# Causal attention block: mask by a select on GpSimd instead of mask matmuls on TensorE, product with V one step later

**Profiler page.** The page is one execution under the profiler, slowest core; times in us unless marked ns, Lnnn a source line. Parts: engine busy times, 40 slices in busy tenths (PEclk is TensorE's granted clock), DMA queues, the critical chain, the costliest instruction groups (busy, mean ns, idle before and its releaser), DMA issues.

```text
span 3376.8 us, 112957 instructions
## 1 busy us (share of the span) xinstructions
PE 2908.8 (86%) x46420; PEld 1552.1 (46%) x46420; DVE 1438.4 (43%) x5208; ACT 1596.3 (47%) x2211; POOL 956.4 (28%) x721
## 2 busy tenths in 40 slices
PE   7999989359898989898989898898989898989984
PEld 5556656114444444444444444453535353535442
DVE  4666666323343434333333344342434343435222
ACT  2332332026555555555545555555555555555560
POOL 3344333131322323232313131323231313132200
PEclk9999999679999999999989999999999999999997
DMA  2112121132324242323232332324242424242320
GB/s 80 60 52 62 62 62 43 53 88 59 93 66 111 63 100 65 99 71 91 79 84 81 81 94 68 104 64 119 45 119 54 116 50 112 56 112 56 95 70 16
DMA packets 189486, 257.92 MB, mean 76 GB/s; under 512 B 20161, under 2 KB 166721, under 8 KB 179777
## 3 DMA queue, kind: packets, MB, share of 16 engines
q1 hardware_dynamic: 188992, 250.72, 28.4%
HBM read 156.27 MB, written 84.93 MB: 71 GB/s over the span
## 4 chain that ended last, share of the span: by engine, by line
issue 28%; PE 25%; POOL 10%; ACT 6%; DMA 5%; DVE 5%; SPq 1%; DVEq 1%; POOLq 0%; ACTq 0%
PE s_s_tile L177 7%; PE s_o_bank L1199 6%; PE s_post_bank L177 6%; PE s_prep_bank L177 5%; ACT s_probs L1271 4%; POOL s_rest L1323 3%; DMA s_x<-x_mix 3%; POOL s_turned_qk L1317 2%; POOL s_x L1309 2%; POOL s_turned_qk L1318 2%; ACT s_part L1257 1%; DMA s_recip_rows<-recip 1%; ACT s_part L1262 1%; PE s_prep_bank L1114 1%; SPq L1039 1%
## 5 line engine op out<-in xcount | busy, mean ns | idle before, releaser
L1271 ACT ACTIVATE s_probs<-s_s_tile 128x1024 f32<-128x1024 f32 (+3 forms) x1536 | 1158.3, 811 | 788.4 <-PE s_s_tile L177 778.0
L177 PE MATMUL s_s_tile<-s_q_rows,s_k_rows 96*32 96x512 bf16 (+3 forms) x12288 | 806.7, 339 | 172.9 <-ACT s_probs L1271 96.4
L1199 PE MATMUL s_o_bank<-s_probs,s_v 128*32 128x512 f32 (+3 forms) x6144 | 647.1, 496 | 3.9 <-ACT s_probs L1271 3.8
L177 PEld LDWEIGHTS s_s_tile<-s_q_rows,s_k_rows 96*32 96x32 bf16 x12288 | 316.0, 98 | 592.4 <-ACT s_probs L1271 346.8
L177 PE MATMUL s_s_tile<-s_identb,s_mask 128*32 128x128 bf16 x8192 | 433.0, 226 | 7.3 <-issue 7.3
L177 PE MATMUL s_prep_bank<-s_prep_xnT,s_w_qk 128*32 128x512 f32 x2048 | 255.7, 620 | 22.1 <-DVE s_rope L1463 21.4
L388 ACT ACTIVATE t_silu<-t_psG,t_b_ig 128x512 f32<-128x512 f32 x128 | 87.9, 687 | 376.9 <-PE t_psG L319 376.9
L177 PEld LDWEIGHTS s_s_tile<-s_identb,s_mask 128*32 128x32 bf16 x8192 | 235.7, 100 | 45.8 <-issue 27.4
L346 PE MATMUL t_psY<-t_w_so,t_silu 128*128 128x256 f32 x1024 | 241.1, 396 | 0.0
L193 POOL TENSOR_TENSOR s_prep_var_eps<-s_prep_moments,c_eps 128x4 f32<-128x4 f32 x64 | 14.8, 231 | 765.2 <-DVE s_prep_moments L187 765.2
L1450 DVE TENSOR_TENSOR s_x<-s_post_bank,s_x 128x512 f32 (+1 forms) x128 | 88.5, 692 | 331.0 <-PE s_post_bank L177 330.9
(11 more groups left out here) (160 smaller groups left out, 3741.2 us busy)
## 6 DMA issues: line engine op xcount, KB each, us to landing
parts<-s_part SPq DMA_DIRECT2D x192, 256.0 KB, 2.2
s_q_rows<-parts SPq DMA_DIRECT2D x96, 256.0 KB, 5.5
s_q_rows<-parts SPq DMA_DIRECT2D x160, 128.0 KB, 3.4
s_k_rows<-parts SPq DMA_DIRECT2D x48, 384.0 KB, 7.4
t_x<-x SPq DMA_DIRECT2D x32, 512.0 KB, 4.3
x_mix<-t_x_out SPq DMA_DIRECT2D x32, 512.0 KB, 3.2
s_x<-x_mix SPq DMA_DIRECT2D x16, 1024.0 KB, 7.6
s_recip_rows<-recip SPq DMA_DIRECT2D x64, 256.0 KB
```

The source lines that it names most:

```text
L177: last = pe.matmul(out[cols], weights[:, cols], moving, start=start, stop=stop, skip_group_check=True)
L1199: last = pe.matmul(o_bank[n % 2][32 * h:32 * h + 32, off:QC], v[:, col:col + 32], probs[:, s % 2, h, off:QC], start=(kb == 0), stop=(kb >= ...
L1271: act.activation(probs[:, s % 2, 2 * p:2 * p + 2, off:QC], s_tile[p][:, :, off:QC], ACT.Exp, scale=float(HD) ** -0.5).then_inc(exped[p], 1)
```

**Timings so far.**

- time, median of 3 runs: 3382.28 us (3378.18 to 3392.43)
- the profiled execution's own time: 3378.67 us
- its span: 3376.8 us
- PE busy: 2908.8 us (86%), 46420 matmuls
- PE weight loads busy: 1552.1 us (46%)
- DVE busy: 1438.4 us (43%)
- ACT busy: 1596.3 us (47%)
- POOL busy: 956.4 us (28%), 721 instructions
- exponentials (L1271): x1536, 1158.3 us busy
- score matmuls (L177, q_rows and k_rows): x12288, 806.7 us busy
- products with V (L1199): x6144, 647.1 us busy
- mask matmuls (L177, identb and mask): x8192, 433.0 us busy

**Task.**

```python
q = _apply_rope(q, cos, sin)
k = _apply_rope(k, cos, sin)
scale = 1.0 / jnp.sqrt(jnp.float32(HEAD_DIM))
scores = jnp.einsum('bhqd,bhkd->bhqk', q, k) * scale
causal = jnp.tril(jnp.ones((Sv, Sv), dtype=bool))
scores = jnp.where(causal[None, None], scores, -jnp.inf)
attn = jax.nn.softmax(scores, axis=-1)
out = jnp.einsum('bhqk,bhkd->bhqd', attn, v)
```

**Patch.** The mask matmuls go. The score of a diagonal block is exponentiated unmasked, and then GpSimd sets the lower triangle of the 4 heads' probabilities to zero in place, 128 partitions by 4 x 128 values of float32, in one `affine_select`. The product with V of step s moves behind the scores of step s + 2, and waits for the select where there is one. The probabilities get three buffers instead of two; waits on the count `used`, copies of sums and the division in the middle of a sequence are shifted by a step. The bias item of the next and the previous sequence, one GpSimd addition of 128x2048, is cut in four of 128x512 in steps of their own. The bf16 identity and the triangle are no longer built.

```diff
-    8: [("turn", 2)], 9: [("turn", 3)], 10: [("zg", 0)], 11: [("zg", 1), ("bias", 0)], 12: [("zg", 2)],
-    13: [("zg", 3)], 14: [("route", 0)], 15: [("tally", 0)], ...
+    8: [("turn", 2)], 9: [("turn", 3)], 10: [("zg", 0)], 11: [("zg", 1), ("bias", 0)], 12: [("zg", 2), ("bias", 1)],
+    13: [("zg", 3), ("bias", 2)], 14: [("route", 0), ("bias", 3)], 15: [("tally", 0)], ...
...
-    22: [("zg", 0)], 23: [("zg", 1)], 25: [("zg", 2)], 26: [("zg", 3)], 27: [("route", 0)], ...
+    22: [("zg", 0), ("bias", 1)], 23: [("zg", 1), ("bias", 2)], 25: [("zg", 2), ("bias", 3)], ...
...
-COPY_AT = {min(e + 1, TAIL): n for n, e in enumerate(SLOT_END)}
-HALF = {SLOT_END[NSLOTS // 2 - 1] + 4: ("recip", 0), SLOT_END[NSLOTS // 2 - 1] + 8: ("scale", 0)}
+PROBS = 3
+COPY_AT = {min(e + 2, TAIL): n for n, e in enumerate(SLOT_END)}
+HALF = {SLOT_END[NSLOTS // 2 - 1] + 5: ("recip", 0), SLOT_END[NSLOTS // 2 - 1] + 9: ("scale", 0)}
+DIAGONAL = [_s for _s, (_hg, _qc, _kb) in enumerate(SLOT_OF) if _kb >= KQ * _qc]
...
-    probs = m.sb("probs", [P, 2, HG, QC])
+    probs = m.sb("probs", [P, PROBS, HG, QC])
...
                     last = quarters(pe, s_tile[p][:, j, off:QC], k_rows[:, hg % 2, h, kb * P:(kb + 1) * P],
-                                    q_rows[:, hg % 2, h, qc * QC + off:(qc + 1) * QC], True, kb < KQ * qc)
-                    if kb >= KQ * qc:
-                        last = quarters(pe, s_tile[p][:, j, off:off + P], mask[:], identb[:], False, True)
+                                    q_rows[:, hg % 2, h, qc * QC + off:(qc + 1) * QC], True, True)
...
-            for p in range(2):
-                pe.wait_ge(exped[p], b * STEPS + s + 2)
+            if kb >= KQ * qc:
+                pe.wait_ge(masked, b * NDIAG + DIAGONAL.index(s) + 1)
+            else:
+                for p in range(2):
+                    pe.wait_ge(exped[p], b * STEPS + s + 2)
...
-                if b is not None and s < STEPS:
-                    weigh_v(b, s)
+                if b is not None and s > 0:
+                    weigh_v(b, s - 1)
...
+        def cut(b, s):
+            hg, qc, kb = SLOT_OF[s]
+            off = (kb - KQ * qc) * P
+            for p in range(2):
+                pool.wait_ge(exped[p], b * STEPS + s + 2)
+            pool.sem_inc(cut_waited, 1)
+            block_of = probs[:, s % PROBS, :, off:off + P]
+            pool.affine_select(out=block_of, in_=block_of, compare_op=ALU.is_ge, fill=0.0, base=0,
+                               pattern=[[0, HG], [1, P]], channel_multiplier=-1).then_inc(masked, 1)
+
         def iteration(b, p, q):
             for s in range(STEPS + 1):
+                if b is not None and s in DIAGONAL:
+                    cut(b, s)
                 if p is not None:
                     for kind, k in PREP.get(s, ()):
```

More of the change, by code:

```diff
@@ L693 @@
     0: [("stats", 0)], 1: [("stats", 1), ("norm", 0)], 4: [("turn", 0)], 5: [("turn", 1), ("norm", 1)],
-    8: [("turn", 2)], 9: [("turn", 3)], 10: [("zg", 0)], 11: [("zg", 1), ("bias", 0)], 12: [("zg", 2)],
-    13: [("zg", 3)], 14: [("route", 0)], 15: [("tally", 0)], 16: [("gate_exp", 0)], 17: [("weigh", 0)], 18: [("zturn", 0)],
+    8: [("turn", 2)], 9: [("turn", 3)], 10: [("zg", 0)], 11: [("zg", 1), ("bias", 0)], 12: [("zg", 2), ("bias", 1)],
+    13: [("zg", 3), ("bias", 2)], 14: [("route", 0), ("bias", 3)], 15: [("tally", 0)], 16: [("gate_exp", 0)], 17: [("weigh", 0)], 18: [("zturn", 0)],
     19: [("zturn", 1)], 20: [("y", 0)], 21: [("y", 1)], 22: [("y", 2), ("stats", 2)], 23: [("y", 3), ("norm", 2)],
@@ L706 @@
     15: [("turn", 0)], 16: [("turn", 1)], 17: [("norm", 1)], 19: [("turn", 2)], 20: [("turn", 3)], 21: [("bias", 0)],
-    22: [("zg", 0)], 23: [("zg", 1)], 25: [("zg", 2)], 26: [("zg", 3)], 27: [("route", 0)], 29: [("gate_exp", 0)],
+    22: [("zg", 0), ("bias", 1)], 23: [("zg", 1), ("bias", 2)], 25: [("zg", 2), ("bias", 3)], 26: [("zg", 3)], 27: [("route", 0)], 29: [("gate_exp", 0)],
     30: [("weigh", 0)], 33: [("zturn", 0)], 34: [("zturn", 1)], 35: [("y", 0)], 36: [("y", 1)], 38: [("y", 2)],
@@ L718 @@
 HGSTEPS = STEPS // NHG
-COPY_AT = {min(e + 1, TAIL): n for n, e in enumerate(SLOT_END)}
-HALF = {SLOT_END[NSLOTS // 2 - 1] + 4: ("recip", 0), SLOT_END[NSLOTS // 2 - 1] + 8: ("scale", 0)}
+PROBS = 3
+COPY_AT = {min(e + 2, TAIL): n for n, e in enumerate(SLOT_END)}
+HALF = {SLOT_END[NSLOTS // 2 - 1] + 5: ("recip", 0), SLOT_END[NSLOTS // 2 - 1] + 9: ("scale", 0)}
+DIAGONAL = [_s for _s, (_hg, _qc, _kb) in enumerate(SLOT_OF) if _kb >= KQ * _qc]
+NDIAG = len(DIAGONAL)
 DEN = QC // 4
@@ L876, in sequence_programs @@
     cos, sin = m.sb("cos", [P, S]), m.sb("sin", [P, S])
-    identb, mask = m.sb("identb", [P, P], BF16), m.sb("mask", [P, P], BF16)
     q_rows, k_rows = m.sb("q_rows", [n_rows, 2, HG, S], BF16), m.sb("k_rows", [n_rows, 2, HG, S], BF16)
@@ L928, in sequence_programs @@
     exped = [m.sem(f"exped{p}") for p in range(2)]
-    used, copied = m.sem("used"), m.sem("copied")
+    used, copied, masked, cut_waited = m.sem("used"), m.sem("copied"), m.sem("masked"), m.sem("cut_waited")
     checked, rotated = m.sem("checked"), m.sem("rotated")
@@ L985, in rows @@
             if not (isinstance(b, int) and b == 0 and hg == 1):
-                sp.wait_ge(used, b * STEPS + HGSTEPS * (hg - 1) + 2)
+                sp.wait_ge(used, b * STEPS + HGSTEPS * (hg - 1) + PROBS)
             span = slice(hg * HG * S, (hg + 1) * HG * S)
@@ L1001, in first_rows @@
             if not (isinstance(b, int) and b == 0):
-                sp.wait_ge(used, b * STEPS - HGSTEPS + 2)
+                sp.wait_ge(used, b * STEPS - HGSTEPS + PROBS)
             tok = slice(g * QC, (g + 1) * QC)
@@ L1199, in weigh_v @@
                 last = pe.matmul(o_bank[n % 2][32 * h:32 * h + 32, off:QC], v[:, col:col + 32],
-                                 probs[:, s % 2, h, off:QC], start=(kb == 0), stop=(kb >= KQ * qc),
+                                 probs[:, s % PROBS, h, off:QC], start=(kb == 0), stop=(kb >= KQ * qc),
                                  skip_group_check=True)
@@ L1223, in tensor @@
             pe.wait_ge(ones_ready, 1)
-        pe.sem_inc(used, 2)
+        pe.sem_inc(used, PROBS)
         sequences(pe, iteration, bank_a, bank_b)
@@ L1270, in exps @@
                 act.wait_ge(scored[p], b * STEPS + s + 1)
-                act.activation(probs[:, s % 2, 2 * p:2 * p + 2, off:QC], s_tile[p][:, :, off:QC], ACT.Exp,
+                act.activation(probs[:, s % PROBS, 2 * p:2 * p + 2, off:QC], s_tile[p][:, :, off:QC], ACT.Exp,
                                scale=float(HD) ** -0.5).then_inc(exped[p], 1)
@@ L1306, in side_item @@
             if kind == "bias":
-                pool.wait_ge(side.xn_ready, b * side.norms + 2)
-                pool.tensor_tensor(at(x, b % 3), at(x, b % 3), row_bcast(half_b[:], TS, [P, TS, D]),
-                                   ALU.add).then_inc(side.biased, 1)
+                if k == 0:
+                    pool.wait_ge(side.xn_ready, b * side.norms + 2)
+                rows = at(x, b % 3)[:, 2 * k:2 * k + 2, :]
+                pool.tensor_tensor(rows, rows, row_bcast(half_b[:], 2, [P, 2, D]), ALU.add).then_inc(side.biased, 1)
             if kind == "high":
@@ L1345, in iteration @@
                             check_range(q)
-        pool.memset(identb[:], 0.0)
-        pool.memset(mask[:], 0.0)
         pool.memset(seen[:], 0.0)
@@ L1351, in gpsimd @@
         pool.iota(iota[:], pattern=[[1, NT]], base=0, channel_multiplier=0, allow_small_or_imprecise_dtypes=True)
[L1352 to L1357, removed]
         pool.drain()
@@ L1446, in side_item @@
                 if kind == "y":
-                    dve.wait_ge(side.biased, b + 1)
+                    dve.wait_ge(side.biased, b * 4 + k + 1)
                 dve.wait_ge(side.full, n)
@@ L1467, in side_item @@
                 if not isinstance(b, int) or b > 0:
-                    dve.wait_ge(used, (b - 1) * STEPS + STEPS - TS + 2 * k + 4)
+                    dve.wait_ge(used, (b - 1) * STEPS + STEPS - TS + 2 * k + 2 + PROBS)
                 for t in range(2):
@@ L1478, in copy_sums @@
             hg, qc = n // NQC, n % NQC
-            dve.wait_ge(used, b * STEPS + SLOT_END[n] + 3)
+            dve.wait_ge(used, b * STEPS + SLOT_END[n] + 1 + PROBS)
             if hg % 2 == 0:
```

**Effect.** Change in run time: +1.6%.

The changed kernel takes 3436.61 us, the median of 4 runs (3433.13 to 3442.28), against 3384.24 us for the kernel before in 4 runs. The ratio is 1.0162, with a 95% interval from 1.0146 to 1.0178: it is slower by 52.4 us. The profiled execution took 3436.26 us, with a span of 3434.6 us. TensorE is busy less (2860.6 us against 2908.8), ScalarE as before, and GpSimd 1283.2 us against 956.4.

A forecast was written before the change was run, and what follows sets the result against it. TensorE was taken to bound most of a sequence, the load of x and the division the turn. 3382 us, less 93 for masks, plus 16 for selects at the split, gave 3305 us, 8 times in 10 between 3260 and 3385.

The forecast's parts named there:

- What bounds the kernel: Well inside a sequence TensorE, busy 24.15 of 25 us; around the turn the load of x and the previous sequence's division.
- Matmuls removed: Mask matmuls gone from TensorE: 0.23 us a step, 118 us over 512 steps, of which 93 us shorten the time.
- 15 us for the turn: Taken off the 118 us for steps 0 to 3 of each sequence, where TensorE waits anyway (16 x 0.92 us).
- 10 us for waits elsewhere: Taken off the 118 us for waits of TensorE outside the turn.
- Cost of a select: On GpSimd, 512 columns take at most 1.17 us, four times the 293 ns of 128 columns; up to 600 us in all.
- busy 45% of the span: GpSimd's busy share once the selects add up to 600 us of work.
- A select has a step's time to finish and mostly hides: On GpSimd, with the product with V a step later, a select has about 3.5 us, except where q and k split.
- 16 us, for steps 32 to 43: Selects of steps 32 to 39 queue with 2.14 us subtractions, some pushing the q and k split: one microsecond a sequence.
- The slower way that it named, 3519 us: Eight selects push the split by 1.17 us each, TensorE waits about 5 us more a sequence: 230 us; slower by over 0.5%: 0.17.
- The later product: Product with V one step later, giving selects time to finish; no cost of its own in the sum.

**Why the prediction was wrong.**

The prediction was 3305 us, between 3260 and 3385, and faster with a chance of 0.72. The kernel takes 3436.6 us, 52.4 us slower than before.

**What bounds the kernel: right in the main.** The prediction said that TensorE bounds most of a sequence, and that at the turn from one sequence to the next the load of x and the division end last. TensorE was busy 1758.9 of 1966.0 us in twelve sequences of the kernel before. Where x came late, TensorE's first transpose of it started 16.1 to 16.3 us behind the load, in the kernel before, without its masks, and with four items moved on GpSimd. But x landed between 6.0 and 11.4 us after its load was issued, and in twelve sequences of the kernel before only 4.2 of 207.1 us of idle time ended with the normalised x, and 4.3 us with the division.

**Matmuls removed: right per step, wrong in sum.** Taking the mask out frees 0.23 us of TensorE in each of 512 steps, 118 us in all, and the trace after shows just that. The prediction let 93 us of it reach the end. With the mask matmuls alone taken out of the kernel before, it became 42.7 us faster. Only 15 us for the turn and 10 us for waits elsewhere had been taken off. In twelve sequences the busy time of scores and masks fell by 88.8 us, but the time by 30.6 us. TensorE's idle time grew by 23.6 us, nearly all of it in waits for ScalarE's exponentials (71.6 to 95.1 us). The other 34 us or so is busy time that the remaining matmuls gained, 21.1 us of it in the products with V; the mean granted clock fell from 0.96 to 0.95, and that the clock accounts for all of it is not shown. What is taken out of TensorE partly comes back as waiting, so the idle time of the kernel before does not tell what the kernel after will wait.

**Cost of a select: a safe bound.** It was held to be at most 1.17 us, and measured 0.64 us. GpSimd was to be busy 45% of the span, and was busy 37%.

**"A select has a step's time to finish and mostly hides": the step that failed.** This was true of the select and false of its queue. GpSimd works its items in program order, and some of them wait for other engines. Small items that finish the statistics of a normalisation, hung on steps 0, 12 and 24, stood ahead of the selects of steps 1, 13 and 25. At the turn such an item waits for the next sequence's x, which has only begun to load. The select's input was ready by 1896.70, the select started at 1904.08, and TensorE idled 6.58 us; at the other two places it idled 1.97 and 1.87 us. Over twelve sequences this was 101.3 us of waiting for selects. Before the change the item at the turn was late too, and in twelve sequences no wait of TensorE named GpSimd. The change made GpSimd a link between ScalarE and TensorE in 32 of 48 steps without asking what already stood in its line.

**The main cause of the measured outcome is this queueing of selects on GpSimd behind items that wait for other engines.** With four statistics items (of steps 0, 1, 12 and 24) moved behind the selects on GpSimd, and nothing else touched, the kernel took 3341.3 us, 39.3 us faster than before instead of 52.4 us slower. The order is worth 91.7 us. With the two items at the turn moved alone the kernel was 12.8 us slower than before, so they are worth 39.6 us, and the other two 52.1 us. With the selects left out and everything else as in the change it took 3354.7 us, so the selects cost 78.4 us in the bad places and nothing visible in the good ones. Not all of the 91.7 us was waiting for selects. Over twelve sequences those waits fell by 52.1 us with the items at the turn moved, but by only 22.3 us more with the other two, as one of these waits went from the select of step 13 to that of step 14 (1.97 and 1.68 us).

**The danger was looked for in the wrong place.** The prediction charged 16 us, for steps 32 to 43, where GpSimd splits q and k with operations of 2.14 us. In the sequence read no select was waited for there. Those are long operations whose inputs are ready; the harm came from items of 0.2 to 1.0 us whose inputs were not. The slower way that it named, 3519 us, put the loss in that same stretch.

**The same matmuls taking longer was left out.** Between the change as made and the one with four items moved, twelve sequences differ by 65.5 us. Of these 41.7 us are idle time of TensorE, and 23.8 us are the same matmuls taking longer, at a mean granted clock of 0.93 instead of 0.95. At the turn of the change as made the granted clock was 0.51 over 20 us in which TensorE was busy 11.77 us. But with the items at the turn moved only 3.3 of the 23.8 us came back, and the rest with the other two; the reason stays open.

**The later product was put at nothing.** With the selects left out, the change was still 16.7 us slower than the kernel before without its masks. That is the later product with the third buffer, the shifted copies and division, and the bias in four parts; which of them costs is open.

In sum, against the kernel before: -42.7 us for the masks, +16.7 us for the later product and what came with it, +78.4 us for selects behind statistics make +52.4 us. The terms are differences from one kernel to the next, so they add up by their making; each rests on its own run.

**What to carry to other kernels.**

Before an engine is made a link in a chain that was short, read its whole program around the new item, not its busy share: the item waits for everything ahead of it, and for everything those wait for. A queue that was 28% busy was no room for an operation of 0.64 us until the items that wait for a load were put behind it. Moving the late item by one place can move the wait with it, as it did here from one select to the next. And price work removed from the bounding engine by a run or by what its partners can follow; here 42.7 of 118 us came through.

**What the runs showed of the hardware.**

VectorE's normalisation of x was slower in the changed kernel and its variants. Its mean duration in the stretch 1000 to 3300 us was 408 ns before, 482 ns with the additions of the bias in four parts and no selects, 522 ns in the change as made, and 611 ns with four items moved. Here is one such place in the trace of the change as made, four of them taking 2.88 us, where four took 1.38 us at the turn, beside small items of 128x4 values on GpSimd:

```profile
1974.77 2.88 DVE L200 TENSOR_SCALAR s_prep_xn<-s_x,s_prep_moments,s_prep_rstd 128x256 f32 x4
1975.23 1.30 POOL L1314 TENSOR_TENSOR s_x<-s_x,s_half_b 128x512 f32 x1
1976.50 0.69 POOL L1348 TENSOR_SCALAR_AFFINE_SELECT s_probs<-s_probs 128x512 f32<-128x512 f32 x1
```

The Trainium skill, page GPSIMD Engine Reference, section Key points, says that GpSimd shares its SBUF interfaces with VectorE and contends with some of its modes. These rows agree with a contention between the two; which mode the normalisation ran in they don't show. GpSimd's side lost little: the addition took 1.30 us against 1.28 us elsewhere. The fastest kernel with selects has the slowest normalisation, so it did not decide the outcome.
